# Two transformer layers: another order of steps in the dense phases between self- and cross-attention

**Profile.** One profiled execution on the slowest core, in us unless ns is written; L12 is line 12 of the kernel. 1 busy time (PEld: TensorE's weight loads), 2 busy tenths in 40 slices (PEclk: granted clock), 3 DMA queues, 4 the chain that ended last, 5 costly groups with the idle time before them and its releaser, 6 DMA issues. The chain is left out here.

```text
span 3360.3 us, 47971 instructions
## 1 busy us (share of the span) xinstructions
PE 2930.6 (87%) x15594; PEld 1771.1 (53%) x15594; DVE 2157.4 (64%) x3832; ACT 1892.6 (56%) x3213; POOL 794.0 (24%) x1128
## 2 busy tenths in 40 slices
PE   4979999978696999998968999969978577899999
PEld 3754444447454888887841111111117332788888
DVE  4658888838453444343649999968878685444443
ACT  3328888854353233232549999989985355233322
POOL 1013112104651000000026878200003371200000
PEclk8979999989798999998975555555559898899999
DMA  7663333326662000000568576366622213110000
GB/s 186 211 178 106 103 107 106 101 56 165 155 181 64 20 10 9 19 0 21 153 162 168 133 149 129 66 87 84 92 54 96 80 48 93 28 35 17 25 17 16
DMA packets 369942, 296.56 MB, mean 88 GB/s; under 512 B 186342, under 2 KB 294430, under 8 KB 369758
## 3 DMA queue, kind: packets, MB, share of 16 engines
q1 hardware_dynamic: 361518, 277.73, 34.2%
q0 software_dynamic: 6128, 14.59, 1.6%
q10 hardware_dynamic: 2112, 1.97, 0.4%
HBM read 177.54 MB, written 114.52 MB: 87 GB/s over the span
## 5 line engine op out<-in xcount | busy, mean ns | idle before, releaser
L1509 PE MATMUL nat<-k_stack,q_stack 48*128 48x512 bf16 x640 | 380.7, 604 | 71.3 <-DMA k_stack<-k1w 30.7
L1308 DVE TENSOR_REDUCE neg_max<-nat 128x1 f32<-128x512 f32 x640 | 400.7, 682 | 64.5 <-PE nat L1171 64.3
L1543 DVE TENSOR_REDUCE m_all<-nat 128x1 f32<-128x512 f32 x640 | 423.3, 691 | 18.2 <-PE nat L1509 17.9
L1563 ACT ACTIVATE nat<-nat,m_all 128x512 f32<-128x512 f32 x640 | 427.7, 2126 | 3.2 <-DVE m_all L1543 3.2
L754 POOL TENSOR_TENSOR rstd<-var_eps,neghalf 128x4 f32<-128x4 f32 x48 | 51.8, 1079 | 1584.0 <-DVE var_eps L965 1583.9
L1563 ACT ACTIVATION_READ_ACCUMULATOR nat<-nat,m_all 128x1 f32 x640 | 403.6, 1671 | 0.0
L986 DVE SCALAR_TENSOR_TENSOR ff<-outp,bias,gel 128x512 f32<-128x512 f32 x160 | 120.1, 751 | 417.2 <-PE outp L377 417.2
L1244 ACT ACTIVATE probs<-sT 128x1024 f32<-128x1024 f32 x320 | 327.9, 1027 | 90.7 <-PE sT L1180 83.5
L905 ACT ACTIVATE gel<-outp,bias 128x512 f32<-128x512 f32 x160 | 110.0, 688 | 351.7 <-PE outp L377 351.7
L1747 ACT ACTIVATE exps<-sT 128x1024 f32<-128x1024 f32 x320 | 293.4, 1575 | 8.9 <-PE sT L1696 8.9
L909 ACT CAST ff_hi<-ff 128x512 fp32r<-128x512 f32 x160 | 99.2, 620 | 311.7 <-DVE ff L986 311.7
(11 more groups left out here) (496 smaller groups left out, 7138.8 us busy)
## 6 DMA issues: line engine op xcount, KB each, us to landing
v<-vpad SPq DMA_DIRECT2D x64, 320.0 KB, 2.8
q_stack<-q_part SPq DMA_DIRECT2D x90, 160.0 KB, 5.9
k_stack<-k1w SPq DMA_DIRECT2D x90, 160.0 KB, 10.7
q_stack<-q_hi SPq DMA_DIRECT2D x160, 64.0 KB, 2.6
k_stack<-k_hi SPq DMA_DIRECT2D x160, 64.0 KB, 2.2
v_stack<-v SPq DMA_DIRECT2D x40, 256.0 KB, 3.1
q_stack<-q_hi SPq DMA_DIRECT2D x80, 128.0 KB, 2.8
raw<-v SPq DMA_DIRECT2D x16, 640.0 KB, 15.7
```

The lines of the kernel that those rows point to most:

```text
L1308: dve.tensor_reduce(neg_max[:, n % 2, qt, 2 * pr + ab:2 * pr + ab + 1], nat[(16 * (n + 2) + t) % 3][:, :], AX.X, ALU.max, negate=True).the ...
L1509: pe.matmul(bank[i % NAT][:, :], q_stack[half, slot, g, pr, qt * P:(qt + 1) * P], k_stack[half, slot, g, pr, :], start=True, stop=True).th ...
L1543: dve.tensor_reduce(k.m_all[:, column(i // TILES, i % TILES)], bank[i % NAT][:, :], AX.X, ALU.max, negate=True).then_inc(s["e_max_ready"], 1)
L1563: act.activation(b[:, :], b[:, :], ACT.Exp, bias=k.m_all[:, col], accum_out=k.s_all[:, col]).then_inc(s["a_nat_free"], 1)
```

**Old kernel.**

- median of 3 runs: 3367.14 us (3362.05 to 3375.29)
- the profiled execution: 3362.05 us, span 3360.3 us
- PE busy: 2930.6 us (87%)
- DVE busy: 2157.4 us (64%)
- ACT busy: 1892.6 us (56%)
- changed phase, layer 0: about 722 to 870 us
- changed phase, layer 1: about 2515 to 2640 us

**Computes.**

```python
h1 = _ln(x, n1_g, n1_b)
x = _attn(h1, h1, q1, k1, v1, o1_w, o1_b, heads) + x
h2 = _ln(x, n2_g, n2_b)
x = _attn(h2, context, q2, k2, v2, o2_w, o2_b, heads) + x
h3 = _ln(x, n3_g, n3_b)
...
```

**Modification.** In the branch with an output projection and no feed-forward, the steps are put in another order: `oT` of tiles 0 and 1 goes to the end of the round and works three samples ahead, `oT` of tile 2 to the front of the round, two ahead. The step `double`, in which ACT copies part of `z`, is gone from the list; ACT makes that copy in its `norm` step instead, ahead of the copies of q items 1 and 2. And a transpose into a zT bank now waits until DVE has made `hT_lo` from the bank's former tile, where it waited until ACT had made `hT_hi`.

```diff
         elif has_o:
-            ahead = {"oT": 2, "oproj": 2, "stats": 1, "norm": 1, "double": 1, "zT": 1}
-            body = [("stats", 0), *oT[0:2], items[0], oT[2], ("norm", 0), items[1], items[2], oproj[0], ("double", 0),
-                    zT[0], zT[1], oproj[1], zT[2], oproj[2], oproj[3]]
+            ahead = {"oT": 3, oT[2]: 2, "oproj": 2, "stats": 1, "norm": 1, "zT": 1}
+            body = [oT[2], ("stats", 0), items[0], ("norm", 0), items[1], items[2], oproj[0], zT[0], zT[1], oproj[1],
+                    zT[2], oproj[2], oproj[3], *oT[0:2]]
         else:
...
         def bank_free(eng, st, b):
 
             g, n, uses = turned[st]
-            if g == "zT":
-                if not isinstance(b, int) or b * uses + n >= 2:
-                    eng.wait_ge(s["hT_hi_done"], at["hT_hi_done"] + b * uses + n - 1)
-                return
             eng.wait_ge(s[g + "_drained"], at[g + "_drained"] + b * uses + n + 1)
...
                         act.copy(oT_hi[:, m, :], src).then_inc(s["oT_hi_done"], 1)
-                    elif kind == "double":
+                    elif kind == "norm" and act_doubles:
                         act.wait_ge(s["z_most"], at["z_most"] + b + 1)
                         act.copy(z[:, :, D:ZCOL], z[:, :, 2 * P:D]).then_inc(s["z_ready"], 1)
```

**Effect.** Slower: a run takes 0.82% more time than it did.

The changed kernel takes 3396.89 us (median of 4 runs, 3391.07 to 3398.12) against 3367.5 us before: ratio 1.0082, 95% interval 1.0059 to 1.0105, so 29 us slower.

The account below looks back on a forecast made before the run. TensorE was taken to set the pace in the two phases; about 31 us over the steady samples plus 5 for filling, less 6 absorbed, gave plus 30 us: 3397 us, range 3368 to 3418.

Parts of the forecast that it names:

- TensorE sets the pace in these phases: Two dense phases with q and output projection: TensorE sets the pace, its waits short, the largest targeted one 10.9 us.
- The third oT transpose would keep its wait of 1.32 us: Third oT transpose: it still needs oT_lo of the first, so a wait near the present 1.32 us stays.
- Statistics behind all oT_lo would start 4.5 us after the first oT transpose and make zT wait 1.3 us: DVE statistics: start 4.5 us after the first oT transpose, before 1.07; zT waits about 1.3 us more per sample.
- The doubling ahead of two q copies would delay h by 1.2 us: ACT doubling of z: two q copies of 0.58 us then delay the h copies by 1.2 us and hold DVE.
- The third zT would wait for the 0.69 us of hT_lo: zT of the third tile: started 0.02 us after hT_lo of the first began, now waits for its 0.69 us.
- 2.7 us a sample in layer 0 and 2.1 in layer 1: Steady samples: layer 0 loses about 2.7 us each, layer 1 by the same chain without oT transposes about 2.1.
- Filling: Start of the phases: the first sample's statistics wait for the second sample's attention, adding about 5 us.
- 31 us in the rounds: Both layers: the losses per sample over six to seven steady samples come to about 31 us.
- less 6 for waits that absorb each other: Whole total: some of the loss is absorbed in other waits, for which 6 us are taken off.
- The opposite outcome, 3350 us: Both layers: idle DVE and ACT take the new order, oT_lo waits of 10.9 us and about as much go; faster, 0.05.

**Why the prediction was right, and which of its steps were not.**

The prediction said 3397 us, 30 us slower, and the changed kernel took 3396.89 us against 3367.5. The total is right. Of the terms behind it some are too large and others were left out, and they happen to offset each other; that part is luck.

**The main cause** is two parts of the change that act together. On DVE the layer norm's statistics now wait behind three oT_lo splits, which makes z or the q split behind them late. And a zT bank is given back only after hT_lo, which stops TensorE before the third zT for 1.7 to 1.9 us a sample (14.0 us in layer 0, 14.3 us in layer 1). With ACT's copy of a part of z (the doubling) alone put back in its old place the kernel still took 3393.85 us. With the bank release alone put back it took 3375.09 us, with the oT steps alone put back 3378.73 us. On the kernel before (3367 to 3369 us in those runs) the new oT order alone gave 3375.16 us, the later bank release alone 3380.10 us. By the length of the two changed phases, in one profiled run of each kernel: oT order alone +12.7 us, bank release alone +10.0 us, both without the moved doubling +29.2 us, the whole change +29.5 us. So 6.5 us belong to the two together.

By the medians of the whole time the parts weigh otherwise: oT order alone +6.1 us (95% interval 3.0 to 9.4), bank release alone +13.0 us (7.1 to 14.8), both +24.8 us, which leaves 5.7 us for the two together. That both parts cost time holds by either account. How much each costs alone does not come out the same, and that the two together cost more than their sum is seen in the traces, while the medians alone do not tell it from their scatter.

Two things in the traces account for the part that belongs to both. In layer 0 the new oT order moves hT_lo beside POOL's w_lo, where it is slow, and only the later bank release lets the third zT wait for it: a round is 0.55 us longer than the two parts alone explain. And with both parts TensorE's clock fell to its lower level four times between the second and the last z of the two layers, with the bank release alone twice, with the oT order alone not at all, at about 1.5 us each. An estimate from these numbers is 5 x 0.55 + 2 x 1.5 = 5.8 us.

| growth of the two phases, us | layer 0 | layer 1 |
|---|---|---|
| oT order alone | +8.2 | +4.5 |
| bank release alone | +2.1 | +7.9 |
| both | +14.6 | +14.6 |
| whole change | +15.9 | +13.5 |
| whole change, TensorE kept busy | +13.7 | +9.3 |

Step by step (a round is the time from one sample's z to the next one's):

- *TensorE sets the pace in these phases.* Wrong for the changed kernel. With 1.2 us of needless matmuls more in a round, the rounds stayed at 17.0 and 14.8 us. The pace is that of the chain of steps that crosses DVE and ACT.
- *The third oT transpose would keep its wait of 1.32 us.* Right: 1.04 us. Moving the first two transposes forward takes nothing from the chain of transpose, ACT copy and DVE split that the third waits for; 3.3 us were won over eight samples (10.9 to 7.6).
- *Statistics behind all oT_lo would start 4.5 us after the first oT transpose and make zT wait 1.3 us.* Right in kind. They started 4.0 us after it (806.51 to 810.51), where it had been 1.07. In layer 1 zT waited 0.75 to 0.82 us for z in a round. In the rounds of layer 0 zT did not wait: z took 2.05 us instead of 2.66 and ended in time. The price came elsewhere, a wait of 0.79 us before the third q item, because st_lo of the first now stood behind the statistics on DVE. With this part alone a round grew by 1.0 us in layer 0 and 0.4 in layer 1.
- *The doubling ahead of two q copies would delay h by 1.2 us.* Wrong: its place cost nothing that the runs resolve. In layer 0, with z ready at 799.13 and zT transposed only from 799.79, ACT had time for the doubling and both copies before h at 800.51, 0.72 us after the transposes began, as before. In layer 1 h started 1.17 us after the transposes instead of 0.77, and this 0.4 us did not show in the rounds. I had counted the copies behind a z that came late, instead of beside the transposes.
- *The third zT would wait for the 0.69 us of hT_lo.* Too small: the waits are 1.7 us in layer 0 and 1.9 in layer 1. In layer 0 hT_lo now falls beside POOL's w_lo and took 1.63 us; with the later bank release alone it did not, took 0.69 us, and the wait was 0.73, as forecast. In layer 1 the first hT_lo had taken 1.83 us before the change too, beside POOL's bias add (1.43 us after it), but then no matmul waited for it, only ACT for 0.62 us. Part of the wait is paid for by the wait for the residual add before the fourth oproj (0.64 and 1.03 us), which is gone from the changed kernel. In a round the later release costs nothing alone in layer 0 (15.42 us both ways), 0.55 us there on top of the new oT order, and about 0.6 us in layer 1.
- *2.7 us a sample in layer 0 and 2.1 in layer 1.* Too large: rounds grew by 1.56 and 0.99 us (15.42 to 16.98, 13.83 to 14.82).
- *Filling, the time until the rounds are steady, would add 5 us, because the first statistics wait for the second sample.* About right: up to the second z the phases lost 3.3 and 3.0 us. In layer 0 the first statistics started at 742.96 us, right behind the second sample's oT_lo, where it had been 739.96.
- *Left out: the clock, and the ends of the phases.* In four rounds TensorE's granted clock fell to 1.2 GHz for about 3 us, and three of these rounds lie between the second and the seventh z and cost 1.4 to 1.6 us each. With needless matmuls in the place of 1.2 us of the wait, the rounds kept their length and these stretches went; the two phases took 6.5 us less. So idle time was what let the clock fall here. Across the kernels it is the same: in each of the four that let TensorE wait 1.9 us before the third zT in layer 1, the clock fell in the rounds two to four times, and in the three that give the bank back early it never did. The Trainium skill says under "TensorE: Matmul & The Clock Gate", Part 1 ("What's actually happening"): "the default state is throttled, and activity releases the throttle". These runs agree: the falls went when 1.2 us of matmuls were put in the place of a wait. The section "A second HAM failure mode: psum-queue depth-cycling" of the same page of the Trainium skill tells of short idle times between groups of matmuls that make the clock swing, and the full clock in the rounds of the kernel with the bank release put back, whose regular waits are at most 1.0 us, fits it too.

The sum of what was measured, layer 0 and 1 together: 6.3 us in filling (up to the second z), 12.7 us of waits in the ten rounds from there to the seventh z of each layer (5 x 1.56 and 5 x 0.99), 4.4 us for the three half-clock rounds among them, 2.1 us between the seventh and eighth z, where one round more ran at half clock, and 4.0 us of ends after the last z. That makes 29.5 us. The prediction had 31 us in the rounds, less 6 for waits that absorb each other, and 5 in filling. So the rounds were over-estimated by 12 us, and 10.5 us were missing for clock and ends. The total is right because these two offset, not because each term was.

The opposite outcome, 3350 us (by its own terms, twice 10.9 us off, rather 3345), would have needed the moved transposes to remove the wait for oT_lo. They left 7.6 of its 10.9 us in layer 0. In layer 1 this wait was 17.0 us, 11.9 of it a single one at the start, and 15.0 us stayed. The waits for hT_lo, z and st_lo came on top.

**What to carry to other kernels.**

In a stage where several engines walk one list of steps, look for the chain that crosses engines and ask for every step that moves what it now stands in front of: here statistics behind three splits cost 1.0 us a round in layer 0, while a copy moved into a gap cost nothing that could be measured. A buffer given back one operation later costs that operation's time in its new place, with the neighbours it has there (1.6 us, not 0.69), less what an old wait behind it used to take. Give it back after the last operation that uses it: hT_lo reads `h` and `hT_hi`, not the bank. And where TensorE waits more, look at the granted clock too: the waits can be paid twice. Last, a phase measured in one profile and the median of the whole time can differ by as much as the effect (12.7 against 6.1 us for the oT order), so give both.

**What the runs showed of the hardware.**

- TensorE fell to 1.2 GHz after waits of 0.75 and 1.87 us in one round of layer 1, and not in the round before it, which had nearly the same waits (0.82 and 1.86 us). At that level a matmul of 320 columns took 0.47 us where it took 0.31.
- Falls to 1.2 GHz between the second and the last z of the two layers: none in the kernel before, with the oT order alone, or with the bank release alone put back; two with the bank release alone or with the oT order put back; four in the changed kernel and in the one with the doubling put back; none with needless matmuls.
- 1.2 us of needless matmuls in a round made two phases 6.5 us shorter in the trace; the whole time was not shown to be shorter.
- The subtraction hT_lo on DVE (128 x 512, from `h` and `hT_hi`) took 0.69 us alone, and 1.3 to 1.9 us in the rounds where POOL's w_lo or bias add ran at the same time. The subtraction st_lo, of the same size, but with one operand in PSUM (`outp`), took 0.67 us beside the same w_lo. In the rounds of layer 0 hT_lo was slow in the kernels with the new oT order, where w_lo ran beside it, and not in those with the old one, where w_lo ran beside st_lo. No run took POOL's work away, so that the overlap is the reason is read from the traces and was not tried.
